# Two graph attention layers on one core: TensorE reports its products by drains instead of by its matmuls

## The chip, the cores and the metric

One core of a Trainium2 chip runs the whole program. The metric is the device time of one execution in microseconds; before the change it is 2698.01 us, the median of three runs (2697.77 to 2705.04).

## The reference

A graph has 6250 nodes of 128 numbers and 100000 edges, sorted by destination. A first layer adds up the edges' attributes per destination and passes nodes and sums through three dense layers and a layer norm. Then come two attention layers on nodes. Cut to what matters, one of them is

```
src, dst = edges plus one loop per node
xn = layernorm(x);  xp = xn + xn @ Wpos + ... ;  q, k, v = xp @ Wq, xp @ Wk, xp @ Wv   (8 heads of 16)
att   = clip(sum(q[dst] * k[src], per head) / 4)
ex    = exp(att - max);  alpha = ex / sum(ex over the edges of dst)
aggr  = sum over the edges of dst of v[src] * alpha
x = x + aggr @ Wo + bo
x = x + gelu(layernorm(x) @ W1 + b1) @ W2 + b2
```

Everything is float32.

## The kernel before

The edges' sums and the dense layers run first, some 540 us, and the change doesn't touch them. Then each of the two attention layers runs a loop over edges and, beside it, the update of nodes whose edges are already added up (`Updates`).

*The loop.* Edges are cut into steps of 128. Four steps are a quad, 16 quads a body, and a layer has 13 bodies, 208 quads. A quad passes through five engines:

- GpSimd gathers the rows of k and v for each step's sources (L2056), into eight buffers of a quad each; a buffer is free once VectorE has weighed the messages from it (semaphore `msg`). The last quad of a body has two gathers in place of four.
- ScalarE builds for each step a 128x128 matrix of ones and zeros that says which edge belongs to which node of a tile (`select`, L2077 and L2082), and copies its transpose out of PSUM (`copy_t`, L2088).
- TensorE, in quad k, transposes four such matrices for quad k+4 (`transposes`, L2120), spreads the queries to the edges of quad k+2 by four products (`spread`, L2135; each runs as two passes), and adds up the messages of quad k-1 per node by four products (`sums`, L2144; two passes each). Ahead of every fourth quad it loads 16 tile numbers into registers (`load_tiles`, L2124), since the queries' addresses depend on them.
- VectorE multiplies queries and keys (L2212), reduces per head (L2226), weighs the previous quad's messages (`weigh`, L2192), makes the logits (L2235, L2236, L2241), and between these adds the four sums of quad k-2 to the table of nodes (`add`, L2184).
- ScalarE takes the exponential of the logits (L2101).

The sums have two PSUM banks, two steps in each, and are not double buffered. The first two sums of a quad wait until VectorE has taken the first two of the quad before (`added`), the last two until it has taken the last two. VectorE's additions wait for the sums: the first and second for two sums, the third and fourth for all four (`dve.wait_ge(Z.sum, (k0 + k) * QUAD + j // 2 * 2 + 2)`).

*The update.* Two tiles of nodes make a unit. A unit passes through 16 slots, one per quad, so two units are under way at a time, one in its first and one in its second 8 quads. TensorE's stages, by slot: `aggt` 2, `o` 3, `zt` 7, `up` 8, `down` 9, `xt` 12, `qkv` 13; the last two are in the first attention layer only. Most run behind the sums of their quad; `up` and `qkv` are cut in two, one half ahead of the sums (gap 0) and one behind them (gap 1). Once per 8 quads the place of the units is loaded into a register (L1705). The first unit begins in the fourth half body, and the last two of a layer, with what is left of the one before, run after the loop, when all sums are added (`rest`). The next layer's gathers wait for that.

Before the change every signal of TensorE is an update on a matmul: `selt` behind the last transpose of a quad, `qe` behind the last product of a spread, `sum` behind each of the four sums, and one behind each stage of a node update (one per chunk in `up`, one per tile in `qkv`).

Of the kernel before, what the change touches and what calls it, by code (L numbers as in the profile page):

```python
# [25 lines left out]
P = 128  # L26
N, E, D = 6250, 100000, 128
# [112 lines left out]
def gnn_kernel(nc, A, out):  # L140
# [7 lines left out]
    with ctx:  # L148
# [1624 lines left out]
        def pe_update(pe, l):  # L1773
            def transposes(u, rows, part):
                for t in range(u.t):
                    last = pe.transpose(u.bank(0)[:, t * P:(t + 1) * P], rows[:, t, :], ident[:, :])
                last.then_inc(u.sem("pe", part), 1)

            def node_product(u, weights, acts, row, *plus):

                o = u.bank(1)
                pe.matmul(o, ones_f[0:1, :], row.unsqueeze(1).to_broadcast([1, u.t, D]), start=True, stop=True)
                for a in plus:
                    pe.matmul(o, ident[:, :], a, start=False, stop=True, skip_group_check=True)
                for t in range(u.t):
                    for k, (w, act) in enumerate(zip(weights, acts)):
                        last = pe.matmul(o[:, t * P:(t + 1) * P], act[:, t * P:(t + 1) * P], w, start=False,  # L1787
                                         stop=k == len(weights) - 1, skip_group_check=True)
                return last

            def up(u, gap):
                for k in range(gap * UPS // 2, (gap + 1) * UPS // 2):
                    pe.matmul(u.chunk(k), w_up[l][:, k * P:(k + 1) * P], u["t"], start=True, stop=True).then_inc(u.sem("pe"), 1)  # L1793

            def down(u):
                return node_product(u, [w_down[l][:, k, :] for k in range(UPS)],
                                    [u["hid"][:, k * u.cols:(k + 1) * u.cols] for k in range(UPS)], rows_l[l][0:1, 1, :],
                                    *([u["x"]] if u.more else [u["x"], u["x1"]]))

            def project(u, gap):  # L1800

                for t in range(gap, min(gap + 1, u.t)):
                    o = bank[:, UPDATE_BANKS[u.b][(t + 1) % 2], 0:3 * D]
                    pe.matmul(o, u["tn"][:, t * P:(t + 1) * P], w_qkv[l + 1][:, :], start=True, stop=False)
                    pe.matmul(o, ones_3[:, :], bias_rows[l + 1][:, :], start=False, stop=True).then_inc(u.sem("pe", 1), 1)

            def stages(r, u, gap):
                if r == SLOT["up"]:
                    if gap == 0:
                        pe.wait_ge(*u.done("act", "zt_sb"))  # L1810
                    up(u, gap)
                if r == SLOT["qkv"] and u.more:
                    if gap == 0:
                        pe.wait_ge(*u.done("act", "xt_sb"))
                    project(u, gap)
                if gap == 0:
                    return
                if r == SLOT["aggt"]:
                    pe.wait_ge(*u.done("dve", "an"))
                    transposes(u, u["z"], 0)  # L1820
                if r == SLOT["o"]:
                    pe.wait_ge(*u.done("act", "aggt_sb"))
                    node_product(u, [w_o[l][:, :]], [u["t"]], rows_l[l][0:1, 0, :], u.nodes(xcur)).then_inc(u.sem("pe"), 1)
                if r == SLOT["zt"]:
                    pe.wait_ge(*u.done("act", "z0"))
                    if u.again and u.more:
                        pe.wait_ge(*u_before(u).done("dve", f"qkv{u.t - 1}"))
                    transposes(u, u["z"], 0)
                if r == SLOT["down"]:
                    pe.wait_ge(*u.done("act", f"up_sb{UPS - 1}"))  # L1830
                    if not u.more:
                        pe.wait_ge(*u.moved("x1"))
                    down(u).then_inc(u.sem("pe"), 1)
                if r == SLOT["xt"] and u.more:
                    pe.wait_ge(*u.done("act", "z1"))
                    transposes(u, u["zn"], 1)
            return stages
# [159 lines left out]
        class Attention:  # L1997

            def __init__(self):  # L2000
                self.kv_in = sems("kv_loaded", KV_QUADS)
                self.idx = sem("idx_staged")
                self.turn = sem("gather_turn")
                self.sel = sem("sel_ready")
                self.dist = sem("dist_ready")
                self.selt = sem("selt_ready")
                self.selt_sb = sem("selt_copied")
                self.qe = sem("q_spread")
                self.prod = sem("prod_ready")
                self.att = sem("att_chain")  # L2010
                self.logit = sem("logits_ready")
                self.ex = sem("exp_ready")
                self.msg = sem("msg_ready")
                self.sum = sem("summed")
                self.added = sem("added")
# [3 lines left out]

        def sums_of(j):  # L2020
            return bank[:, ATT_BANK[2] + j // 2, j % 2 * 256:j % 2 * 256 + MW]

        def run_bodies(eng, body):

# [44 lines left out]
        def act_attention(act, l):  # L2069
# [12 lines left out]
                act.activation(sel[:, r % SEL_SLOTS, :, :], dist, ACT.Relu, scale=-1.0, bias=1.0).then_inc(Z.sel, 1)  # L2082

            def copy_t(k, r):
                act.wait_ge(Z.selt, k0 + k + 1)
                if not (isinstance(k, int) and k < SELT_SLOTS):
                    act.wait_ge(Z.qe, k0 + k - SELT_SLOTS + 1)
                act.activation(sel_t[:, r % SELT_SLOTS, :, :], bank[:, ATT_BANK[0][r % 2], :].rearrange("p (j e) -> p j e", j=QUAD),  # L2088
                               ACT.Copy).then_inc(Z.selt_sb, 1)

# [21 lines left out]
        def pe_attention(pe, l):  # L2112
            k0 = l * AT_QUADS
            update = Updates(pe, l, pe_update(pe, l))
            def transposes(k, r):
                pe.wait_ge(Z.sel, k0 + k + 1)
                if not (isinstance(k, int) and k < 2):
                    pe.wait_ge(Z.selt_sb, k0 + k - 1)
                for j in range(QUAD):
                    m = pe.transpose(bank[:, ATT_BANK[0][r % 2], j * P:(j + 1) * P], sel[:, r % SEL_SLOTS, j, :], ident[:, :])  # L2120
                m.then_inc(Z.selt, 1)

            def load_tiles(step, n):
                _, tiles = nc.values_load_multi_w_load_instructions(  # L2124
# [4 lines left out]
            def spread(k, r, tiles):  # L2129

                pe.wait_ge(Z.selt_sb, k0 + k + 1)
                if not (isinstance(k, int) and k < 2):
                    pe.wait_ge(Z.prod, k0 + k - 1)
                for j in range(QUAD):
                    m = pe.matmul(bank[:, ATT_BANK[1][r % 2], j * D:(j + 1) * D], sel_t[:, r % SELT_SLOTS, j, :],  # L2135
                                  q_all[:, bass.ds(tiles[j], 1), :].rearrange("p t d -> p (t d)"), start=True, stop=True)
                m.then_inc(Z.qe, 1)

            def sums(k, r):
                pe.wait_ge(Z.msg, k0 + k + 1)  # L2140
                for j in range(QUAD):
                    if j % 2 == 0 and not (isinstance(k, int) and k < 1):
                        pe.wait_ge(Z.added, (k0 + k - 1) * QUAD + j + 2)
                    pe.matmul(sums_of(j), sel[:, r % SEL_SLOTS, j, :], msg[:, r % 2, j, :],  # L2144
                              start=True, stop=True).then_inc(Z.sum, 1)

            def body(i, first, last):
                for r in range(QUADS):
                    k = i * QUADS + r
                    if r % GROUP == 0:  # L2150
                        ahead = load_tiles((k + 2) * QUAD, (min(GROUP, QUADS - 2 - r) if last else GROUP) * QUAD)
                    if not (last and r + 4 >= QUADS):
                        transposes(k + 4, r + 4)
                    if not (last and r + 2 >= QUADS):
                        spread(k + 2, r + 2, ahead[r % GROUP * QUAD:])
                    update(i, r, 0)
                    if not (first and r == 0):
                        sums(k - 1, (r - 1) % QUADS)
                    update(i, r, 1)
            for n in range(4):  # L2160
                transposes(n, n)
            begin = load_tiles(0, 2 * QUAD)
            for n in range(2):
                spread(n, n, begin[n * QUAD:])
            run_bodies(pe, body)
            sums(AT_QUADS - 1, QUADS - 1)
            update.rest()

        def dve_attention(dve, l):
# [34 lines left out]
            def body(i, first, last):  # L2204

                for r in range(QUADS):
                    k = i * QUADS + r
                    a = att[:, r % 2, :, :]
                    s = r * QUAD % KV_SLOTS
                    dve.wait_ge(Z.qe, k0 + k + 1)  # L2210
# [141 lines left out]
```

## Time and profile before

| | before |
|---|---|
| median of three runs | 2698.01 us |
| the profiled execution | 2698.05 us |
| its span, first to last instruction | 2696.3 us |
| PE (matmuls) busy | 2131.4 us, 79% |
| PEld (weight loads) busy | 1756.8 us, 65% |
| DVE (VectorE) busy | 1981.9 us, 74% |
| ACT (ScalarE) busy | 1700.6 us, 63% |
| POOL (GpSimd) busy | 1855.8 us, 69% |
| mean granted TensorE clock | 0.932 of 2.4 GHz |

Busy shares are means over stages with different limits, so they are read by stage: the first attention layer's loop runs from about 543 to 1580 us, the second's from about 1628 to 2660 us, and both are followed by the rest of the update. Matmuls overlap: the profile gives each the time from its start to its modelled end, so the time that a row of matmuls takes is read from the distance of their starts. A bracket behind a row of the timeline is the idle time of the engine ahead of it and what ended it. Instructions of a sequencer are written with a q (PEldq is TensorE's) and don't count as busy.

### The profile page before, as it was taken

What the parts mean: (1) busy time and instruction counts of PE and PEld (TensorE: products, weight loads), DVE (VectorE), ACT (ScalarE), POOL (GpSimd) and SP (SyncE); (2) the same over time, 40 slices, a digit from 0 to 9 for tenths busy, and PEclk for the clock granted to TensorE, in tenths of its full rate; (3) what the DMA queues carried; (4) which work ended last, traced back from release to release, by engine and by line L of the source; (5) the groups of instructions that cost most, each with busy time, mean ns of one, the idle gap of its engine ahead of it and who ended that gap; (6) DMA issues with size and microseconds to landing.
All of it is one profiled execution on the core that took longest, in us unless ns stands there. A gap on an engine that the chain in (4) does not pass through costs nothing.

```text
span 2696.3 us, 60171 instructions
## 1 busy us (share of the span) xinstructions
PE 2131.4 (79%) x13853; PEld 1756.8 (65%) x13854; DVE 1981.9 (74%) x7060; ACT 1700.6 (63%) x4472; POOL 1855.8 (69%) x1968
## 2 busy tenths in 40 slices
PE   5999977766788788788887876678778788787777
PEld 5988943355676667666776654566666666666656
DVE  7898948756777778877888765677667777677765
ACT  5866646465676676676676635556666666666663
POOL 5755445477777777777777726777777777777773
PEclk9999969789989999999899997999999999999998
DMA  6876724233334434434434313333333333333332
GB/s 194 266 217 213 214 63 125 96 101 104 109 115 118 120 112 118 118 113 118 119 113 118 116 58 99 105 107 109 110 112 112 106 112 111 107 111 109 108 109 58
DMA packets 186624, 326.71 MB, mean 121 GB/s; under 512 B 38934, under 2 KB 100435, under 8 KB 186336
## 3 DMA queue, kind: packets, MB, share of 16 engines
q0 software_dynamic: 80208, 216.22, 28.2%
q1 hardware_dynamic: 105392, 106.64, 12.8%
q14 instruction: 219, 1.79, 0.2%
q8 instruction: 69, 1.13, 0.2%
q10 hardware_dynamic: 736, 0.93, 0.1%
HBM read 291.29 MB, written 20.71 MB: 116 GB/s over the span
## 4 chain that ended last, share of the span: by engine, by line
POOL 49%; issue 20%; PE 14%; DVE 8%; DMA 5%; DVEq 1%; ACT 1%; POOLq 1%; ACTq 0%; SPq 0%
POOL arena L2056 48%; PE bank L1095 7%; DMA arena<-kv_rows,idx_stage 4%; PE bank L2144 1%; PE bank L1100 1%; DVE arena L2192 1%; DVE aggregate L2184 1%; DVE bn L1518 1%; PE bank L1399 1%; POOL norm_stat L1362 1%; PE bank L1787 1%; PE bank L1404 1%; PE bank L1416 1%; ACT arena L1465 1%; DVEq L2173 0%
## 5 line engine op out<-in xcount | busy, mean ns | idle before, releaser
L2056 POOL DMA_INDIRECT arena<-kv_rows,idx_stage x1612 | 1570.8, 974 | 555.1 <-issue 475.9
L2144 PE MATMUL bank<-arena 128*128 128x136 f32 x3328 | 605.9, 314 | 244.8 <-DVE aggregate L2184 238.3
L2144 PEld LDWEIGHTS bank<-arena 128*128 128x128 f32 x3328 | 478.4, 204 | 361.0 <-DVE aggregate L2184 262.2
L2135 PE MATMUL bank<-queries,arena 128*128 x3328 | 492.2, 294 | 154.1 <-DVE arena L2212 150.7
L2212 DVE TENSOR_TENSOR arena<-bank,arena 128x512 f32<-128x512 f32 x416 | 287.0, 690 | 432.9 <-DMA arena<-kv_rows,idx_stage 362.4
L2184 DVE TENSOR_TENSOR aggregate<-bank,aggregate 128x136 f32 x1664 | 491.6, 295 | 105.6 <-issue 44.2
L2135 PEld LDWEIGHTS bank<-queries,arena 128*128 128x128 f32 x3328 | 435.9, 204 | 199.0 <-issue 197.1
L2077 ACT ACTIVATE arena<-iota_n,at_negdst 128x128 f32<-128x128 f32 x1664 | 528.0, 395 | 3.5 <-DMA queries<-arena 1.8
L2101 ACT ACTIVATE arena<-arena 128x32 f32<-128x32 f32 x416 | 93.3, 224 | 437.5 <-DVE arena L2241 272.7
L2120 PE MATMUL bank<-ident,arena 128*128 128x128 f32 x1664 | 274.4, 291 | 61.7 <-issue 33.5
L2192 DVE TENSOR_TENSOR arena<-arena 128x512 f32<-128x512 f32 x416 | 284.0, 683 | 16.9 <-ACT arena L2101 16.9
L2226 DVE TENSOR_REDUCE arena<-arena 128x32 f32<-128x512 f32 x416 | 281.2, 676 | 0.2
L2082 ACT ACTIVATE arena<-arena 128x512 f32<-128x512 f32 x416 | 262.1, 630 | 14.7
L2120 PEld LDWEIGHTS bank<-ident,arena 128*128 128x128 f32 x1664 | 207.5, 150 | 92.1 <-issue 62.1
L1841 ACT ACTIVATE arena<-bank 128x256 f32<-128x256 f32 (+1 forms) x225 | 84.2, 377 | 282.3 <-PE bank L1787 188.8
L1095 PE MATMUL bank<-arena 128*128 128x128 f32 x1952 | 244.9, 285 | 21.4 <-DVE aggregate L1148 12.6
L2088 ACT ACTIVATE arena<-bank 128x512 f32<-128x512 f32 x416 | 244.4, 587 | 17.5 <-issue 9.5
L1095 PEld LDWEIGHTS bank<-arena 128*128 128x128 f32 x1952 | 235.1, 200 | 24.7 <-issue 22.2
L1050 POOL TENSOR_SCALAR arena<-iota_n,arena 128x128 f32<-128x128 f32 x120 | 103.3, 873 | 101.0 <-PE bank L1095 92.8
L1027 ACT ACTIVATE arena<-iota_n,arena 128x128 f32<-128x128 f32 x488 | 148.7, 387 | 17.7 <-DVE arena L582 17.7
L1035 ACT ACTIVATE arena<-arena 128x512 f32<-128x512 f32 x122 | 76.7, 631 | 86.6 <-PE bank L1095 86.6
L1793 PE MATMUL bank<-arena,w_up 128*128 128x256 f32 (+1 forms) x400 | 111.8, 409 | 1.5 <-ACT arena L1841 0.4
(329 smaller groups left out, 2682.2 us busy)
## 6 DMA issues: line engine op xcount, KB each, us to landing
arena<-in_edge_attr_dram SPq DMA_DIRECT2D x244, 256.0 KB, 3.6
arena<-kv_rows,idx_stage POOLq DMA_INDIRECT x1612
kv_rows<-arena SPq DMA_DIRECT2D x12, 512.0 KB, 3.8
kv_rows<-arena SPq DMA_DIRECT2D x24, 256.0 KB, 2.4
queries<-in_x_dram SPq DMA_DIRECT2D x12, 256.0 KB, 3.6
arena<-in_x_dram SPq DMA_DIRECT2D x12, 256.0 KB, 4.0
x_rows<-arena SPq DMA_DIRECT2D x12, 256.0 KB, 3.0
x_stream<-arena SPq DMA_DIRECT2D x12, 256.0 KB, 2.3
```

What stands on the lines that cost most here:

```text
L1095: last = pe.matmul(bank[:, 4 + s, 0:P], es_attr[:, h, s, j, :], es_sel[:, h, s, j, :], start=j == 0, stop=j == ES_SUB - 1)
L2056: pool.indirect_dma_start(kv[:, n, :], None, kv_dram[l], bass.IndirectOffsetOnAxis(idx_stage[:, half % 2, n:n + 1], 0)).then_inc(Z.kv_in[s ...
L2077: m = act.activation(dist[:, j, :], iota_n[:, :], ACT.Abs, bias=at_negdst[:, bass.ds(step + j, 1)])
L2082: act.activation(sel[:, r % SEL_SLOTS, :, :], dist, ACT.Relu, scale=-1.0, bias=1.0).then_inc(Z.sel, 1)
L2088: act.activation(sel_t[:, r % SELT_SLOTS, :, :], bank[:, ATT_BANK[0][r % 2], :].rearrange("p (j e) -> p j e", j=QUAD), ACT.Copy).then_inc( ...
L2120: m = pe.transpose(bank[:, ATT_BANK[0][r % 2], j * P:(j + 1) * P], sel[:, r % SEL_SLOTS, j, :], ident[:, :])
L2135: m = pe.matmul(bank[:, ATT_BANK[1][r % 2], j * D:(j + 1) * D], sel_t[:, r % SELT_SLOTS, j, :], q_all[:, bass.ds(tiles[j], 1), :].rearrang ...
L2144: pe.matmul(sums_of(j), sel[:, r % SEL_SLOTS, j, :], msg[:, r % 2, j, :], start=True, stop=True).then_inc(Z.sum, 1)
L2184: dve.tensor_tensor(a, sums_of(j), a, ALU.add).then_inc(Z.added, 1)
L2192: dve.tensor_tensor(msg[:, r % 2, :, 0:D].rearrange("p j (h c) -> p j h c", h=HEADS), kv[:, s:s + QUAD, D:2 * D].rearrange("p j (h c) -> p ...
L2212: dve.tensor_tensor(prod[:, r % 2, :, :], bank[:, ATT_BANK[1][r % 2], :].rearrange("p (j d) -> p j d", j=QUAD), kv[:, s:s + QUAD, 0:D], AL ...
L2226: dve.tensor_reduce(a[:, 0, :], prod[:, r % 2, :, :].rearrange("p j (h c) -> p (j h) c", h=HEADS), AX_X, ALU.add).then_inc(Z.att, 1)
```

## The change

TensorE's matmuls of the attention layers no longer update semaphores. In their place stands a drain, an instruction of the engine's sequencer, that does it. In the loop there are two per quad: one behind transposes and spread together, with a new semaphore `ahead` that takes the place of `selt` and `qe`, and one behind the four sums, which adds 4 to `sum` at once. In the update there is one per stage; `up` and `qkv` have one for each of their two parts. Ahead of the loop the four first transposes have a drain each and the first two spreads one together. The waits of ScalarE and VectorE on `selt` and `qe` become waits on `ahead`, with the counts that `turned_by` and `spread_by` give.

```
 def transposes(u, rows, part):
     for t in range(u.t):
-        last = pe.transpose(u.bank(0)[:, t * P:(t + 1) * P], rows[:, t, :], ident[:, :])
-    last.then_inc(u.sem("pe", part), 1)
+        pe.transpose(u.bank(0)[:, t * P:(t + 1) * P], rows[:, t, :], ident[:, :])
+    pe.drain().then_inc(u.sem("pe", part), 1)
...
 def up(u, gap):
     for k in range(gap * UPS // 2, (gap + 1) * UPS // 2):
-        pe.matmul(u.chunk(k), w_up[l][:, k * P:(k + 1) * P], u["t"], start=True, stop=True).then_inc(u.sem("pe"), 1)
+        pe.matmul(u.chunk(k), w_up[l][:, k * P:(k + 1) * P], u["t"], start=True, stop=True)
+    pe.drain().then_inc(u.sem("pe"), UPS // 2)
...
+AHEAD = 5
+PASSES = AHEAD + AT_QUADS - 2
+def passed_by(l, i):
+    return l * PASSES + AHEAD + 1 + i
+def spread_by(l, k):
+    return l * PASSES + AHEAD if isinstance(k, int) and k < 2 else passed_by(l, k - 2)
+def turned_by(l, k):
+    return l * PASSES + 1 + k if isinstance(k, int) and k < 4 else passed_by(l, k - 4)
...
 def copy_t(k, r):
-    act.wait_ge(Z.selt, k0 + k + 1)
     if not (isinstance(k, int) and k < SELT_SLOTS):
-        act.wait_ge(Z.qe, k0 + k - SELT_SLOTS + 1)
+        act.wait_ge(Z.ahead, spread_by(l, k - SELT_SLOTS))
+    act.wait_ge(Z.ahead, turned_by(l, k))
...
 def sums(k, r):
...
-        pe.matmul(sums_of(j), sel[:, r % SEL_SLOTS, j, :], msg[:, r % 2, j, :],
-                  start=True, stop=True).then_inc(Z.sum, 1)
+        pe.matmul(sums_of(j), sel[:, r % SEL_SLOTS, j, :], msg[:, r % 2, j, :], start=True, stop=True)
+    pe.drain().then_inc(Z.sum, QUAD)
...
     if not (last and r + 2 >= QUADS):
         spread(k + 2, r + 2, ahead[r % GROUP * QUAD:])
+        pe.drain().then_inc(Z.ahead, 1)
```

`node_product` (the stages `o` and `down`) and `project` (`qkv`) change in the same way.

## Rows read from the trace of the kernel before

**Rows 1.** The page: its span, and the chain that ended last by engine.

```profile
span 2696.3 us, 60171 instructions
...
POOL 49%; issue 20%; PE 14%; DVE 8%; DMA 5%; DVEq 1%; ACT 1%; POOLq 1%; ACTq 0%; SPq 0%
```

**Rows 2.** Windows: busy PE, PEld, DVE, ACT, POOL (count); clock, DMA, GB/s; both layers.

```profile
976.00:1055.00 79.00, 64.47 (x414) 53.27 (x413) 62.76 (x250) 54.19 (x144) 60.27 (x62) 0.96 0.40 116
2060.00:2139.00 79.00, 62.11 (x404) 51.40 (x404) 55.97 (x201) 52.30 (x136) 60.11 (x63) 0.98 0.38 109
```

**Rows 3.** Waits of layer 0's full stretch, 660 to 1580 us: total, times, longest.

```profile
POOL arena L2056 <- issue: 212.7, 698, 0.3
...
PE bank L2144 <- DVE aggregate L2184: 119.9, 168, 3.2
DVE arena L2212 <- DMA arena<-kv_rows,idx_stage: 115.9, 98, 2.7
```

**Rows 4.** Timeline of TensorE in layer 0: start us, us, instruction, count, idle before.

```profile
1205.35 0.73 PE L2144 MATMUL bank<-arena 128*128 128x136 f32 x4 [0.55 <-DVE aggregate L2184]
1206.01 0.69 PE L1782 MATMUL bank<-rows_l,ones_f 1*128 1x256 f32 x2
...
1207.62 0.60 PE L2120 MATMUL bank<-ident,arena 128*128 128x128 f32 x4
1208.05 1.06 PE L2135 MATMUL bank<-queries,arena 128*128 x8
1208.95 1.09 PE L2144 MATMUL bank<-arena 128*128 128x136 f32 x8
...
1210.56 0.66 PE L2120 MATMUL bank<-ident,arena 128*128 128x128 f32 x4 [0.30 <-ACT arena L2082]
...
1211.94 0.81 PE L1804 MATMUL bank<-w_qkv,arena 128*128 128x384 f32 x2
...
1212.95 0.73 PE L2144 MATMUL bank<-arena 128*128 128x136 f32 x4
```

**Rows 5.** The same timeline of TensorE at two stages of the update, up and down.

```profile
1270.19 1.13 PE L1793 MATMUL bank<-arena,w_up 128*128 128x256 f32 x4
1271.15 1.44 PE L2144 MATMUL bank<-arena 128*128 128x136 f32 x8
...
1275.75 0.69 PE L1782 MATMUL bank<-rows_l,ones_f 1*128 1x256 f32 x2
...
1278.70 0.60 PE L2120 MATMUL bank<-ident,arena 128*128 128x128 f32 x4
```

**Rows 6.** Timeline of all engines where TensorE's sequencer waits for VectorE's product.

```profile
1268.09 0.69 DVE L2212 TENSOR_TENSOR arena<-bank,arena 128x512 f32<-128x512 f32 x1 [3.18 <-issue]
...
1268.93 0.37 PE L2135 MATMUL bank<-queries,arena 128*128 x1 [1.22 <-DVE arena L2212]
```

**Rows 7.** Sequencers' instructions by line: count, ns min/median/max, first and last start.

```profile
L148 POOLq DRAIN  x1: 24035/24035/24035, 2641.5 to 2641.5; - x1
...
L2124 PEldq TENSOR_LOAD <-at_nt x106: 587/1106/1123, 549.9 to 2644.4; - x106
...
L1705 PEldq TENSOR_LOAD <-unit_base x48: 313/546/562, 669.1 to 2665.7; - x48
```

**Rows 8.** Timeline of VectorE: a heavy quad, and one with no stage.

```profile
1255.27 0.69 DVE L2212 TENSOR_TENSOR arena<-bank,arena 128x512 f32<-128x512 f32 x1 [1.11 <-DMA arena<-kv_rows,idx_stage]
...
1261.17 0.69 DVE L2212 TENSOR_TENSOR arena<-bank,arena 128x512 f32<-128x512 f32 x1
...
1271.51 0.30 DVE L2184 TENSOR_TENSOR aggregate<-bank,aggregate 128x136 f32 x1
1271.73 0.68 DVE L2212 TENSOR_TENSOR arena<-bank,arena 128x512 f32<-128x512 f32 x1
1272.38 0.30 DVE L2184 TENSOR_TENSOR aggregate<-bank,aggregate 128x136 f32 x1
...
1275.07 0.69 DVE L2212 TENSOR_TENSOR arena<-bank,arena 128x512 f32<-128x512 f32 x1
```

More of the change, by code:

```diff
@@ L1786, in node_product @@
                     for k, (w, act) in enumerate(zip(weights, acts)):
-                        last = pe.matmul(o[:, t * P:(t + 1) * P], act[:, t * P:(t + 1) * P], w, start=False,
-                                         stop=k == len(weights) - 1, skip_group_check=True)
-                return last
+                        pe.matmul(o[:, t * P:(t + 1) * P], act[:, t * P:(t + 1) * P], w, start=False,
+                                  stop=k == len(weights) - 1, skip_group_check=True)
+                pe.drain().then_inc(u.sem("pe"), 1)
             def up(u, gap):
                 for k in range(gap * UPS // 2, (gap + 1) * UPS // 2):
-                    pe.matmul(u.chunk(k), w_up[l][:, k * P:(k + 1) * P], u["t"], start=True, stop=True).then_inc(u.sem("pe"), 1)
+                    pe.matmul(u.chunk(k), w_up[l][:, k * P:(k + 1) * P], u["t"], start=True, stop=True)
+                pe.drain().then_inc(u.sem("pe"), UPS // 2)
             def down(u):
-                return node_product(u, [w_down[l][:, k, :] for k in range(UPS)],
-                                    [u["hid"][:, k * u.cols:(k + 1) * u.cols] for k in range(UPS)], rows_l[l][0:1, 1, :],
-                                    *([u["x"]] if u.more else [u["x"], u["x1"]]))
+                node_product(u, [w_down[l][:, k, :] for k in range(UPS)],
+                             [u["hid"][:, k * u.cols:(k + 1) * u.cols] for k in range(UPS)], rows_l[l][0:1, 1, :],
+                             *([u["x"]] if u.more else [u["x"], u["x1"]]))
             def project(u, gap):
@@ L1804, in project @@
                     pe.matmul(o, u["tn"][:, t * P:(t + 1) * P], w_qkv[l + 1][:, :], start=True, stop=False)
-                    pe.matmul(o, ones_3[:, :], bias_rows[l + 1][:, :], start=False, stop=True).then_inc(u.sem("pe", 1), 1)
+                    pe.matmul(o, ones_3[:, :], bias_rows[l + 1][:, :], start=False, stop=True)
+                    pe.drain().then_inc(u.sem("pe", 1), 1)
             def stages(r, u, gap):
@@ L1822, in stages @@
                     pe.wait_ge(*u.done("act", "aggt_sb"))
-                    node_product(u, [w_o[l][:, :]], [u["t"]], rows_l[l][0:1, 0, :], u.nodes(xcur)).then_inc(u.sem("pe"), 1)
+                    node_product(u, [w_o[l][:, :]], [u["t"]], rows_l[l][0:1, 0, :], u.nodes(xcur))
                 if r == SLOT["zt"]:
@@ L1832, in stages @@
                         pe.wait_ge(*u.moved("x1"))
-                    down(u).then_inc(u.sem("pe"), 1)
+                    down(u)
                 if r == SLOT["xt"] and u.more:
@@ L2005, in __init__ @@
                 self.dist = sem("dist_ready")
-                self.selt = sem("selt_ready")
                 self.selt_sb = sem("selt_copied")
-                self.qe = sem("q_spread")
+                self.ahead = sem("turned_and_spread")
                 self.prod = sem("prod_ready")
@@ L2119, in transposes @@
                 for j in range(QUAD):
-                    m = pe.transpose(bank[:, ATT_BANK[0][r % 2], j * P:(j + 1) * P], sel[:, r % SEL_SLOTS, j, :], ident[:, :])
-                m.then_inc(Z.selt, 1)
+                    pe.transpose(bank[:, ATT_BANK[0][r % 2], j * P:(j + 1) * P], sel[:, r % SEL_SLOTS, j, :], ident[:, :])
             def load_tiles(step, n):
@@ L2134, in spread @@
                 for j in range(QUAD):
-                    m = pe.matmul(bank[:, ATT_BANK[1][r % 2], j * D:(j + 1) * D], sel_t[:, r % SELT_SLOTS, j, :],
-                                  q_all[:, bass.ds(tiles[j], 1), :].rearrange("p t d -> p (t d)"), start=True, stop=True)
-                m.then_inc(Z.qe, 1)
+                    pe.matmul(bank[:, ATT_BANK[1][r % 2], j * D:(j + 1) * D], sel_t[:, r % SELT_SLOTS, j, :],
+                              q_all[:, bass.ds(tiles[j], 1), :].rearrange("p t d -> p (t d)"), start=True, stop=True)
             def sums(k, r):
@@ L2161, in pe_attention @@
                 transposes(n, n)
+                pe.drain().then_inc(Z.ahead, 1)
             begin = load_tiles(0, 2 * QUAD)
@@ L2164, in pe_attention @@
                 spread(n, n, begin[n * QUAD:])
+            pe.drain().then_inc(Z.ahead, 1)
             run_bodies(pe, body)
@@ L2209, in body @@
                     s = r * QUAD % KV_SLOTS
-                    dve.wait_ge(Z.qe, k0 + k + 1)
+                    dve.wait_ge(Z.ahead, spread_by(l, k))
                     dve.wait_ge(Z.kv_in[s // QUAD], gathered(k0 // QUADS + i, r))
```

## The prediction

> **What bounds the kernel now.** The chain of waits comes first [rows 1]: the reader is to see that GpSimd's row gathers (L2056) make up about half of it and that most of the rest is "issue", the short pauses between gathers. The windows by stage come second [rows 2]: in a stretch of 79 us, which is 16 quads of the attention loop, GpSimd issues 62 gathers whichever layer it is, so a quad costs 79/16 = 4.94 us and half a body (8 quads, one pass of a node update through its slots) 39.5 us. Third, the waits [rows 3]: in the full stretch of layer 0, VectorE waits 115.9 us for gathers to land, while GpSimd's own idle time is its 0.3 us pauses, 212.7 us. So GpSimd sets the pace, and every other engine has room as long as its own 8 quads fit into 39.5 us. TensorE's share is 64.5 of 79 us in layer 0 and 62.1 in layer 1 [rows 2], at a granted clock of 0.96 and 0.98 of the 2.4 GHz level. The question is what the drains add to TensorE and whether the sum still fits.
>
> **What the change removes and adds.** Removed: six semaphore updates by matmuls per quad (one behind the transposes, one behind the spread, four behind the sums) and those of the node update. They cost nothing today: 8 sums with four updates take 1.09 us, 8 spread passes with one take 1.06 us [rows 4], which with ends 0.28 us behind the starts is a spacing of 0.115 and 0.112 us, and the next group starts on that spacing. Added, per quad: drain A behind transposes and spread, drain B behind the sums. Added, per half body: one drain per stage of the update, two for up and two for qkv, so 9 in layer 0 and 6 in layer 1, which has no xt and qkv. That makes 16 + 9 = 25 drains per half body in layer 0 and 22 in layer 1.
>
> **The price c of one drain.** A drain that waits for the engine holds TensorE's sequencer, which today runs ahead and has the waits, address registers and loads behind it done while matmuls still run. No row shows a drain of a busy TensorE. The nearest is GpSimd's at the end, which held its sequencer for 24.0 us until the last gathers were through [rows 7]. If TensorE's does the same, c has three parts. (1) The tail: the last matmul ends 0.28 us after its start where the next one would start 0.11 us after it [rows 4], 0.16 us. (2) The sequencer's way from an idle engine to the next weight load: VectorE's product ends at 1268.78 and the first spread matmul that waits for it starts at 1268.93, with one register instruction between [rows 6], 0.15 us; behind B there are two or three such instructions, so 0.25 us. (3) The first matmul after idle time is slow: four transposes take 0.66 us instead of 0.60, four sums 0.73 [rows 4] where half of eight in a row would take 0.63, so 0.06 to 0.10 us. That is 0.41 us for A, 0.47 for B and for a stage; I take c = 0.45 us. Ends: 0, if the drain holds nothing behind it; 0.6 us, if three register instructions stand behind it and the drain itself adds a tenth.
>
> What the Trainium skill states bears on (1): by "PSUM — Partial Sum Buffer", section "Engine vs sequencer instructions", a drain waits for the engine to go fully idle, and the page advises to attach an update to the matmul itself. GpSimd's 24.0 us agree [rows 7]. A drain that only followed the queue would leave c near the lower end, which is the first rival.
>
> Two things more lose their cover, as they now stand behind a drain: the load of 16 tile numbers twice per half body (L2124, 1.106 us and 0.15 us to restart, 1.25 us each) and of the units' places once (L1705, 0.55 us with 0.2 us around it, 0.75 us) [rows 7]. Together 3.25 us; today they pass while queued matmuls run.
>
> **TensorE's half body, layer 0.** Transposes 4 x 0.11, spread 8 x 0.112, sums 8 x 0.115 us: 2.25 us per quad, 18.0 us. The update: o 1.6 us (1206.01 to 1207.62 [rows 4]); up twice 0.96 (1270.19 to 1271.15), down 2.95 (1275.75 to 1278.70) [rows 5]; qkv twice 1.0 (1211.94 to 1212.95 [rows 4]); aggt, zt and xt 0.22 each, as two transposes: 9.1 us. Drains 25 x 0.45 = 11.25 us. Loads 3.25 us. Sum 41.6 us.
>
> The second half of a quad's sums waits for VectorE's last addition, so TensorE and VectorE meet once per quad and the slower one counts. A quad without a stage costs TensorE 2.25 + 0.9 = 3.15 us. VectorE's own is 3.34 us (1271.73 to 1275.07 [rows 8]) and gets longer: its first addition now waits for all four sums and the drain, where two sums were enough. From the end of the last addition (1271.81) the four sums take 0.73 us, with drain and restart about 0.9, so it starts at 1272.7 instead of 1272.38 [rows 8], 0.3 us later: 3.65 us. VectorE's heaviest quad, with the qkv additions, takes 5.9 us (1255.27 to 1261.17 [rows 8]) against 3.15 + 1.45 = 4.6 for TensorE. So VectorE adds about 1.3 us in that quad, 0.5 to 0.75 us in the one behind it and 0.1 elsewhere, 2.1 us in all: 43.7 us. The terms hold at the full clock; at 0.96 the 27.1 us of matmuls take 1.1 us more. Low stretches may become rarer, as long waits do; I take 0.7 us. That is 44.4 us where the gathers need 39.5: 4.9 us more, in 22 half bodies (of 26, the first three have no update and one has half a unit), 108 us. The eight gather buffers don't give it back: they let GpSimd run ahead, while the layer ends when the last quad is consumed.
>
> **Layer 1.** 18.0 + update 7.4 (no xt and qkv, down 0.5 us longer by two passes for x1, as long as up's) + 22 x 0.45 + 3.25 = 38.6 us; three quads without a stage go by VectorE's 3.65, 1.5 us; clock 0.7 us: 40.8 us against 39.5, 1.3 x 22 = 29 us.
>
> **Ends of the layers.** There stages of three units follow each other without gathers, some 20 drains per layer, about half of them behind work that is waited for anyway: 5 us each, 10 us. Nothing changes before the attention layers.
>
> **Sum.** 108 + 29 + 10 = 147 us on the profiled execution's 2698.05 us (span 2696.3 [rows 1], 1.75 us around it), which is the median of the runs shown, 2698.01, to 0.04 us: 2845 us. With c = 0.3 it is 2730 us (layer 0 alone, 1.15 x 22, and 7), with 0.6 it is 3002 (8.65 x 22, 4.6 x 22 and 13).
>
> **Rivals.**
> - *The drain is hidden, not slower (2701 us).* TensorE waits for VectorE before its sums today, 119.9 us in 168 waits in the full stretch of layer 0 [rows 3], and a drain that falls into such a wait costs nothing; or it holds only its own update. The point is c = 0.25 us: 33.15 us without drains plus 25 c is then the gathers' 39.5, and GpSimd's pace holds in both layers; only the ends cost 3 us. For it: the waits are there. Against: most stand ahead of the sums, so they can cover A, hardly B and the stages.
> - *The clock goes down (3104 us).* TensorE's matmuls fill 27 of 44 us instead of 39.5, and if the granted clock falls to 0.8 on average, layer 0's matmuls take 6.8 us more per half body than at the full one (11.0 x 22 = 242 us over the gathers) and layer 1's 6.4 (7.0 x 22 = 154 us), with the ends 406 us. For it: the granted clock is under 1 in both stretches although matmuls fill four fifths of them [rows 2]. Against: today's 18% of idle time leave 0.96 [rows 2], and the new pauses are shorter than the present waits for VectorE.
> - *Faster (2688 us).* Fewer updates let TensorE's stages at the ends of the layers close up, the ends' 10 us with the other sign. It needs a gain that the spacing of 0.115 us across updates [rows 4] doesn't show, since the loop itself goes by gathers.
>
> **How the numbers follow.** Forecast case (c from 0.3 to 0.6) 0.73, hidden 0.13, clock 0.11, faster 0.03. The likeliest case's own range is 2730 to 3002 us. Reaching down to the hidden case and leaving out the clock's end, the range is 2705 to 3000 us. A measurement of this kernel can tell 0.3%, 8 us, from no change: slower 0.84, within it 0.13, faster 0.03.
>
> **What would show it.** Right: in the windows of the full stretches of layer 0, GpSimd's gathers fall well below 62 in 79 us, and it waits for VectorE's products (L2192); VectorE's wait for gathers nearly vanishes there; every drain on TensorE takes 0.2 to 0.3 us and is followed by a gap of about 0.2 us before the next weight load; the tile loads (L2124) stand in TensorE's idle time; layer 1 loses a third or less of what layer 0 loses. Wrong: gathers still 62 in 79 us, or drains of some 10 ns behind which matmuls go on at 0.11 us, or a loss that is the same in both layers.

## The result and the profile after

The changed kernel takes 2942.15 us (median of nine runs, 2928.96 to 2955.68) against 2697.61 us for the kernel before beside it: ratio 1.0905, 95% interval 1.0883 to 1.0927. It is slower by 245 us where 147 were forecast; the time lies inside the range. The profiled execution took 2952.69 us. Its page has the span and the chain of waits by engine, which answer [rows 1]:

```profile
span 2950.9 us, 61335 instructions
...
PEld 26%; issue 24%; PEldq 14%; DVE 12%; PE 10%; POOL 8%; DVEq 2%; ACT 2%; DMA 1%; ACTq 0%; SPq 0%; POOLq 0%
```

GpSimd has gone from half of the chain to 8%. TensorE, with its weight loads (PEld) and its sequencer (PEldq, in which a drain counts), is half of it now. Two windows of 16 quads each, as in [rows 2], one of each layer:

```profile
981.50:1077.00 95.50, 72.90 (x418) 56.69 (x416) 64.36 (x250) 54.84 (x144) 60.12 (x63) 0.91 0.33 97
2299.50:2390.70 91.20, 69.93 (x404) 55.94 (x404) 55.49 (x200) 52.77 (x137) 60.29 (x62) 0.89 0.33 94
```

The same 62 or 63 gathers that took 79 us now take 95.5 and 91.2. The longest waits of layer 0's full stretch answer [rows 3]:

```profile
DVE aggregate L2199 <- PEq L2157: 217.6, 156, 6.7
POOL arena L2070 <- issue: 186.2, 587, 1.7
POOL arena L2070 <- DVE arena L2207: 157.4, 85, 6.9
```

These three are from 704 us on, the start of the stretch that the table below uses. From 660 us on, where [rows 3] start, VectorE's wait for gathers is

```profile
DVE arena L2227 <- DMA arena<-kv_rows,idx_stage: 14.4, 10, 2.5
```

VectorE hardly waits for gathers any more (14.4 us, 115.9 before [rows 3]; 2.7 of the 14.4 are behind 704 us). It waits for the drain behind the sums (L2157), and GpSimd waits for VectorE's weighing (L2207) to get its buffers back. So TensorE sets the pace. Its timeline shows how, beside [rows 4, 5]:

```profile
1182.50 0.66 PE L2134 MATMUL bank<-ident,arena 128*128 128x128 f32 x4 [0.30 <-issue]
1182.99 1.06 PE L2148 MATMUL bank<-queries,arena 128*128 x8
1184.28 1.19 PE L2156 MATMUL bank<-arena 128*128 128x136 f32 x8 [0.22 <-issue]
1185.68 0.69 PE L1782 MATMUL bank<-rows_l,ones_f 1*128 1x256 f32 x2 [0.21 <-issue]
...
1189.11 0.63 PE L2134 MATMUL bank<-ident,arena 128*128 128x128 f32 x4 [0.33 <-issue]
...
1192.31 0.43 PE L1776 MATMUL bank<-ident,arena 128*128 128x128 f32 x2 [0.22 <-issue]
```

A gap of 0.21 to 0.34 us stands in front of groups that followed without one. A matmul's modelled end is 0.28 us behind its start, so a gap of 0.22 means 0.50 us from start to start, 0.39 more than the usual 0.11; a gap of 0.32 means 0.49 more. Those are prices of single drains, with one and with two sequencer instructions ahead of the next matmul; with none, it is 0.25 us (0.36 from start to start). The sequencer's own instructions, as in [rows 7] (the drain behind the sums and the load of tile numbers; count, ns min/median/max):

```profile
L2157 PEldq DRAIN  x416: 747/1047/2153, 557.5 to 2915.0; - x139
...
L2137 PEldq TENSOR_LOAD <-at_nt x106: 591/1106/1121, 548.0 to 2897.1; - x106
```

For the runs below one table serves: the lengths and mean granted clocks of two full stretches, from VectorE's product of quad 32 to that of quad 200 in each layer. That is 168 quads or 21 half bodies, so a us per half body is 21 in a stretch. The lengths come from windows of each kernel's one profiled execution, like these (columns as in [rows 2]), the medians from all executions. The kernel before, layer 0 and layer 1:

```profile
706.00:1544.00 838.00, 689.31 (x4373) 577.17 (x4371) 667.03 (x2625) 576.11 (x1512) 639.35 (x653) 0.94 0.40 117
1791.00:2627.00 836.00, 659.83 (x4247) 549.93 (x4246) 587.93 (x2099) 551.54 (x1434) 637.08 (x654) 0.96 0.39 110
```

The changed kernel:

```profile
704.00:1692.00 988.00, 756.26 (x4367) 587.72 (x4365) 674.03 (x2625) 575.52 (x1512) 644.70 (x672) 0.92 0.35 101
1956.00:2871.00 915.00, 700.03 (x4244) 562.61 (x4243) 583.09 (x2100) 553.14 (x1428) 648.89 (x669) 0.93 0.36 103
```

And the run with a filler (e7), which is told further down:

```profile
704.00:1652.00 948.00, 768.15 (x4867) 605.15 (x4868) 673.01 (x2623) 575.49 (x1511) 648.54 (x671) 0.98 0.37 106
1919.00:2787.00 868.00, 706.80 (x4748) 578.78 (x4746) 584.70 (x2101) 553.39 (x1429) 654.53 (x670) 1.00 0.38 108
```

| kernel | median us | ratio to before, interval | layer 0, us (clock) | layer 1, us (clock) |
|---|---|---|---|---|
| before | 2697.6 | | 838 (0.94) | 836 (0.96) |
| after | 2942.2 | 1.0905, 1.0883 to 1.0927 | 988 (0.92) | 915 (0.93) |
| e1 no drains, signals late | 2716.5 | 1.006, 1.0037 to 1.0083 | 844 (0.95) | 843 (0.96) |
| e2 drains, signals early | 2891.9 | 1.071, 1.0682 to 1.0739 | 1004 (0.89) | 861 (0.97) |
| e3 none behind sums | 2861.7 | 1.063, 1.0586 to 1.0675 | 941 (0.93) | 883 (0.92) |
| e4 loads beside matmuls | 2834.9 | 1.0503, 1.0483 to 1.0523 | 934 (0.94) | 878 (0.94) |
| e5 none in stages | 2756.4 | 1.0208, 1.0164 to 1.0251 | 879 (0.97) | 836 (0.95) |
| e6 none behind spread | 2811.8 | 1.0413, 1.0373 to 1.0453 | 919 (0.95) | 842 (0.96) |
| e7 filler ahead of loads | 2863.7 | 1.0588, 1.0557 to 1.0618 | 948 (0.98) | 868 (1.00) |
| e8 its control | 2934.4 | 1.0849, 1.0815 to 1.0883 | 968 (0.95) | 918 (0.93) |
| e9 e4 and filler | 2795.8 | 1.0354, 1.0329 to 1.038 | 906 (0.98) | 841 (1.00) |
| e10 drains in stages only | 2755.6 | 1.02, 1.018 to 1.0219 | 884 (0.93) | 836 (0.96) |
| e11 two drains each | 3039.8 | 1.1257, 1.1226 to 1.1287 | 1025 (0.92) | 951 (0.92) |
| e12 e2 and filler | 2813.3 | 1.0404, 1.0378 to 1.043 | 929 (0.98) | 844 (1.00) |

### The profile page after: what moved, and what is told of

The parts are those of the page before. It is cut to its first block, busy times and chain, and to the rows that moved or that the text cites. A ratio compares the mean times of both kernels' runs of the same rounds, so it can differ in the third digit from the quotient of the medians.

```text
span 2950.9 us, 61335 instructions
## 1 busy us (share of the span) xinstructions
PE 2262.1 (77%) x13853; PEld 1787.8 (61%) x13854; DVE 1984.9 (67%) x7060; ACT 1705.7 (58%) x4472; POOL 1842.4 (62%) x1968
## 4 chain that ended last, share of the span: by engine, by line
PEld 26%; issue 24%; PEldq 14%; DVE 12%; PE 10%; POOL 8%; DVEq 2%; ACT 2%; DMA 1%; ACTq 0%; SPq 0%; POOLq 0%
PEld bank L2156 8%; PEld bank L2148 7%; POOL arena L2070 7%; PE bank L1095 7%; PEld bank L1787 4%; PEldq L2157 4%; PEldq L2137 3%; DVE aggregate L2199 3%; PEld bank L2134 3%; PEld bank L1793 2%; PEldq L1789 2%; PEldq L2168 1%; PE bank L1100 1%; PEld bank L1782 1%; PEldq L1807 1%
## 5 line engine op out<-in xcount | busy, mean ns | idle before, releaser
L2156 PE MATMUL bank<-arena 128*128 128x136 f32 x3328 | 572.0, 310 | 195.0 <-DVE aggregate L2199 142.6
L2156 PEld LDWEIGHTS bank<-arena 128*128 128x128 f32 x3328 | 459.1, 203 | 322.8 <-DVE aggregate L2199 164.0
L2148 PE MATMUL bank<-queries,arena 128*128 x3328 | 503.9, 301 | 27.4 <-DVE arena L2227 22.0
L2134 PE MATMUL bank<-ident,arena 128*128 128x128 f32 x1664 | 286.8, 299 | 271.3 <-ACT arena L2102 132.1
L2148 PEld LDWEIGHTS bank<-queries,arena 128*128 128x128 f32 x3328 | 462.6, 215 | 37.1 <-issue 36.6
L2134 PEld LDWEIGHTS bank<-ident,arena 128*128 128x128 f32 x1664 | 188.4, 149 | 361.1 <-issue 323.7
L2207 DVE TENSOR_TENSOR arena<-arena 128x512 f32<-128x512 f32 x416 | 284.6, 684 | 2.3 <-ACT arena L2115 2.3
L2096 ACT ACTIVATE arena<-arena 128x512 f32<-128x512 f32 x416 | 262.1, 630 | 14.7
L2102 ACT ACTIVATE arena<-bank 128x512 f32<-128x512 f32 x416 | 244.7, 588 | 34.6 <-issue 18.1
L1095 PEld LDWEIGHTS bank<-arena 128*128 128x128 f32 x1952 | 232.2, 198 | 24.8 <-issue 24.2
L1857 ACT ACTIVATE arena<-bank,b_up 128x256 f32<-128x256 f32 (+1 forms) x200 | 82.7, 467 | 176.1 <-PEq L1794 175.8
L1793 PE MATMUL bank<-arena,w_up 128*128 128x256 f32 (+1 forms) x400 | 142.7, 490 | 44.4 <-issue 40.1
```

The costliest lines, as they stand in the source:

```text
L1095: last = pe.matmul(bank[:, 4 + s, 0:P], es_attr[:, h, s, j, :], es_sel[:, h, s, j, :], start=j == 0, stop=j == ES_SUB - 1)
L2207: dve.tensor_tensor(msg[:, r % 2, :, 0:D].rearrange("p j (h c) -> p j h c", h=HEADS), kv[:, s:s + QUAD, D:2 * D].rearrange("p j (h c) -> p ...
```

## Experiments

**Is it the drain, or the later signal?** e1 takes all drains out and leaves the signals as late as they are; for the sums it is

```
-    pe.drain().then_inc(Z.sum, QUAD)
+    m.then_inc(Z.sum, QUAD)          # m is the last of the four sums
```

> The changed kernel with every one of its drains taken out and the same increment put on the last matmul ahead of it: signals stay as late and as merged as the change made them (one for turned and spread quads, four sums at once, both up chunks of a gap at once), only the drains are gone. Theory 1 (the drains hold TensorE's sequencer until its array is empty, and only their sum with the loads that they uncover lifts TensorE over the pace of the gathers): 2700 us, within 10 of the kernel before, and GpSimd no longer waits for the weighing. Rival 1 (it is the later signals: VectorE and ScalarE get four sums, or the turned quad, too late): it stays above 2850.

Measured 2716.5 us. GpSimd is 49% of the chain again:

```profile
POOL 49%; issue 20%; PE 15%; DVE 8%; DMA 3%; ACT 2%; DVEq 2%; POOLq 1%; ACTq 0%; SPq 0%
```

Rival 1 falls as the main cause, but the later signals aren't free: 16 to 20 us (0.6% by the ratio, clear of zero), which theory 1 had put within 10. e2 is the opposite, the kernel before with a bare `pe.drain()` at each place:

> The kernel before, with all its signals on the matmuls as they were, and a drain that updates no semaphore at each place where the change has one. Theory 1: as slow as the changed kernel, 2942, or up to 40 less where the earlier signals help VectorE. Rival 1 (late signals): about 2700, as the kernel before. Half and half: in the middle, near 2820.

Measured 2891.9 us: the pauses alone cost 196 us. That is 50 less than with the late signals, more than the 40 that theory 1 allowed. In the profiled executions layer 0 is 16 us longer than the changed kernel's, at a clock of 0.89, and layer 1 54 us shorter, at 0.97; so signals and clock are mixed in the 50, and e12 below parts them.

**Which drains?** e3, e5 and e6 take out one kind each, as in e1's diff.

> The changed kernel, where the four sums of a quad tell by their last matmul and no drain follows them; the drains behind the spread and in the node updates stay. Theory 1: a half body loses 8 drains of 0.39 us (3.1) and, since these drains are what stands ahead of the loads of tile numbers and unit places, up to 3.25 us of uncovered loads: 47.8 - 6.4 = 41.4 in layer 0 against the 39.5 of the gathers, and 44.6 - 6.4 = 38.2 in layer 1, below them. So about 2697 + 22 x 1.9 + some 10 at the layers' ends = 2750, and the granted clock rises. Rival 2 (each drain costs alike, 245 us over 47 a body, with no threshold): 8 of some 23.5 drains a half body are a third, so 2860.

Measured 2861.7 us, a miss for theory 1 and, by itself, rival 2's number. The trace says why. The loads of tile numbers did not come back under cover: 90 of the 106 stand directly behind the drain of a stage in the second gap, with no matmul between, 1.87 us from matmul to matmul. So it was the stages' drains that uncovered them, not those behind the sums.

> The changed kernel, where the stages of a node update tell by their last matmul; the drains behind sums and spread stay. The run without drains after the sums gave 80 us of the 137 that 8 drains of 0.39 us in 44 half bodies are, and its trace has the loads of tile numbers still behind a drain, that of a stage in the second gap (1.87 us from matmul to matmul). Theory 1: 9 stage drains of 0.47 us in a half body of layer 0 and 6 in layer 1 are 4.2 and 2.8 us, 155 us in all, with 8 at the layers' ends, and stage matmuls cover again part of the loads: between 0.58 of this and the whole, 2740 to 2850, most likely 2800; the loss in layer 0 falls more than that in layer 1. Rival 2 (each drain costs alike, 5.2 us for each of 47 a body): 15 of 47, 2864.

> The changed kernel, where the spread's last matmul tells of the turned and the spread quad, and no drain follows it; the drains behind sums and in node updates stay. Theory 1: 8 drains a half body of 0.39 to 0.49 us are 3.5 us, 154 us in all; by the share that came back without the drains after the sums (0.58) 90 us come back, 2850; the loads of tile numbers stay behind a drain, those of unit places get a cover. Rival 2 (each drain costs alike): 16 of 47, 2859. Rival 3 (behind the spread TensorE waits for VectorE's adds anyway, so these drains are hidden): 2930.

Measured 2756.4 and 2811.8 us. Without stage drains 186 us come back, 109 of them in the stretch of layer 0; theory 1 had 2740 to 2850, rival 2 had 2864. Without those behind the spread 130 come back, where 90 were expected, and rival 3, which had them hidden, falls. The loads of the units' places, 46 of 48 of them behind such a drain, are covered again. The transposes, which follow a load of tile numbers in every fourth quad, show it on the pages (busy, mean ns, then the idle time before them). The changed kernel:

```profile
L2134 PE MATMUL bank<-ident,arena 128*128 128x128 f32 x1664 | 286.8, 299 | 271.3 <-ACT arena L2102 132.1
```

e5, without drains in the stages:

```profile
L2134 PE MATMUL bank<-ident,arena 128*128 128x128 f32 x1664 | 273.8, 290 | 127.2 <-issue 52.5
```

e6, without those behind the spread:

```profile
L2134 PE MATMUL bank<-ident,arena 128*128 128x128 f32 x1664 | 280.7, 294 | 266.9 <-ACT arena L2102 131.0
```

271 us of idle time fall to 127 without the stages' drains, and hardly without those behind the spread. The page puts 132 of the 271 down to ScalarE's copy (L2102), a semaphore waited for; e5 has the same copies and loses most of the idle time, so that name isn't the cause. The three gains add up to 397 us, more than the 226 between after and e1: in layer 1 either e5 or e6 alone is enough to get back to the gathers' pace or near it (836 and 842). Rival 2, a fixed price per drain, falls. e10 has the drains of the stages alone:

> The late signals on the last matmuls, and drains in the stages of the node updates only; none behind sums and spread. Taking these drains out of the changed kernel gave 186 us. Theory 1 (a threshold: 18.0 + 9.1 + 9 x 0.47 + 3.25 for the loads + 2.1 where VectorE is late are 36.7 us a half body in layer 0, under the 39.5 of the gathers): 2716 as without drains, and some 8 at the layers' ends, 2725; up to 2745 where a clock that falls at the loads adds its 2 us a half body. Rival 2 (each drain has its price wherever it stands): 2716 + 15/47 of 226 = 2788, or 2880 with the 186 of the opposite edit.

Measured 2755.6 us, 11 past theory 1's upper end and 32 below rival 2's lower. Layer 1 is at the gathers' pace (836), layer 0 is not (884), though the sum was under that pace there. Its clock is 0.93; that single quads with a stage and an uncovered load come late, which a mean over a half body doesn't show, was not tested.

**The loads.** e4 moves three of a body's four loads of tile numbers to where matmuls are queued:

```
-if r % GROUP == 0:
+if r == 0:                            # the body's first load stays where it was
...
 spread(k + 2, r + 2, ahead[r % GROUP * QUAD:])
+if r % GROUP == GROUP - 1 and r + 1 < QUADS:
+    ahead = load_tiles((k + 3) * QUAD, (min(GROUP, QUADS - 3 - r) if last else GROUP) * QUAD)
 pe.drain().then_inc(Z.ahead, 1)
```

> The changed kernel with the same drains, but three of the four loads of tile numbers of a body are issued a quad earlier, between the spread's matmuls and the drain behind them, so that they run beside eight queued matmuls and not behind a drain with nothing queued. Theory 1: 1.5 loads a half body lose 1.25 us each of TensorE's idle time, 1.9 us, so 44 x 1.9 = 82 us less, 2860; down to 2830 where the clock comes back with it. Rival (the loads cost nothing beside the drains, since VectorE's waits set the time): 2940.

Measured 2834.9 us, 107 less with all drains kept. In the stretches 54 and 37 us went, where the loads themselves are 21 x 1.9 = 40; the clock rose by 0.02 and 0.01. So the loads cost about what was put on them; that the rest in layer 0 is the clock's is likely, not shown. The profiled execution took 2862 us at a mean clock of 0.916, as one other did at 0.915, while four took 2830 to 2835 us at 0.930 to 0.933: in this kernel 27 us go with that step of the clock.

**The clock.** A stretch of the changed kernel in TensorE's timeline:

```profile
1165.41 0.73 PE L2156 MATMUL bank<-arena 128*128 128x136 f32 x4 [1.28 <-DVE aggregate L2199]
1166.63 0.73 PE L2156 MATMUL bank<-arena 128*128 128x136 f32 x4 [0.49 <-DVE aggregate L2199]
1167.68 1.08 PE L2134 MATMUL bank<-ident,arena 128*128 128x128 f32 x4 [0.32 <-issue]
1168.56 1.91 PE L2148 MATMUL bank<-queries,arena 128*128 x8
...
1172.29 0.44 PE L1776 MATMUL bank<-ident,arena 128*128 128x128 f32 x2 [0.34 <-issue]
1174.69 1.11 PE L2134 MATMUL bank<-ident,arena 128*128 128x128 f32 x4 [1.97 <-issue]
1175.60 1.92 PE L2148 MATMUL bank<-queries,arena 128*128 x8
1178.45 1.13 PE L1793 MATMUL bank<-arena,w_up 128*128 128x256 f32 x4 [0.94 <-issue]
```

The same stretch in windows (the granted clock is the third number from the end; 0.50 is 1.2 GHz, 1.00 is 2.4):

```profile
1160.00:1167.00 7.00, 4.83 (x30) 3.49 (x31) 5.27 (x21) 2.29 (x9) 3.58 (x5) 1.00 0.45 133
1168.00:1170.50 2.50, 2.47 (x12) 2.18 (x10) 2.43 (x9) 1.88 (x6) 1.90 (x2) 0.50 0.36 105
1171.00:1174.00 3.00, 1.38 (x10) 0.94 (x9) 0.33 (x1) 0.38 (x1) 2.39 (x3) 1.00 0.43 126
1174.60:1177.50 2.90, 2.81 (x12) 2.53 (x12) 2.72 (x10) 1.76 (x5) 1.16 (x2) 0.50 0.31 93
```

Twice the clock is at 1.2 GHz behind a time in which TensorE waited: once 1.28 and 0.49 us for VectorE, once 1.97 us behind the drain of a stage with a load. The eight passes of the spread take 1.92 us there, 1.06 at 2.4 GHz. The chain of waits goes through this load and both spreads, so they are on the path. e7 tests whether work in the pauses at the loads keeps the clock up; the work is without use:

```
     pe.wait_ge(Z.selt_sb, k0 + k - 1)
+if n is not None:     # in every fourth quad; the load stood ahead of the waits
+    for j in range(12):
+        pe.transpose(bank[:, ATT_BANK[0][r % 2], j % QUAD * P:(j % QUAD + 1) * P], sel[:, r % SEL_SLOTS, j % QUAD, :], ident[:, :])
+    tiles = load_tiles(n[0], n[1])
 for j in range(QUAD):
```

> The changed kernel, where the waits ahead of a quad's transposes come before the load of tile numbers, and twelve transposes into the bank that the real ones fill right afterwards are issued between waits and load: work without use that keeps TensorE busy while its sequencer loads (12 x 0.11 = 1.3 us at full rate). Theory 2 (the pauses at the loads are what sends the clock down, and the half-rate stretches behind them are the missing part of the forecast): half-rate time falls from 157 and 130 us a layer toward the 99 and 61 of the kernel before, about 110 us of it, half of which lengthens the path: 2890 or less, though TensorE does more. Rival 4 (the clock doesn't hang on these pauses, or does not matter): 2942, or more by the part of the filler that the load doesn't hide.

e8 is the same without the two lines of the filler:

> The control of the run with the filler: the waits ahead of a quad's transposes come before the load of tile numbers, and nothing is put between. Theory 1: the pause is the same and the waits cost nothing more, 2942 within 15, half-rate time as in the changed kernel. If ScalarE's copy ends late, the load that stood beside this wait comes behind it: up to 44 x 2 x 0.3 = 26 us more, 2970.

Measured 2863.7 us with the filler and 2934.4 for the control without it. TensorE does twelve matmuls more in every fourth quad, and the kernel is 71 us faster than its control, 78 faster than the changed one. Where the sequencer loads, the filler runs, and the spread behind it keeps its 1.06 us:

```profile
1132.36 1.50 PE L2136 MATMUL bank<-ident,arena 128*128 128x128 f32 x12 [0.32 <-issue]
1133.70 0.62 PE L2139 MATMUL bank<-ident,arena 128*128 128x128 f32 x4
1134.15 1.06 PE L2154 MATMUL bank<-queries,arena 128*128 x8
```

The clock rises to 0.98 and 1.00, and the stretches are 40 and 47 us shorter than the changed kernel's (20 and 50 shorter than the control's, in whose profiled execution layer 0 had a clock of 0.95, so single executions differ here). From the windows, half-rate time is (1 - clock) x 2 x length: 158 and 128 us after, 38 and next to none with the filler. The Trainium skill, "TensorE: Matmul & The Clock Gate", section "Terms", puts the penalty at about half of that time, here an estimate of 124 us for the 248 that went. Measured are 87 between the stretches. In the half-rate stretches TensorE is idle for a part; how much of them lay off the path was not measured.

So work in these pauses keeps the clock up. That the pauses at the loads of tile numbers are by themselves what lowers it is not shown: e6 keeps these loads uncovered, 1.87 us from matmul to matmul, and by the same formula has 92 and 67 us at half rate, no more than the kernel before (101 and 67). Which of the pauses, and how many together, send the clock down stays open.

> The changed kernel with all its drains, with both remedies at once: three of the four loads of tile numbers of a body beside the spread's matmuls, and ahead of the fourth, at the body's start, the twelve transposes without use. Theory 2 (drains of 0.25 to 0.49 us are the smaller half; uncovered loads and the clock that falls behind them are the other): the run with the loads beside matmuls alone came to 2835, with 123 and 106 us at half rate in 168 quads of each layer; that brings back about half of it, 95 us of the 114 and more on the path over a whole layer: 2750, between 2730 and 2790. Rival 4 (the drains' own pauses send the clock down as well): the half-rate time stays above 80 us a layer, and it takes 2810 or more.

This kernel has e4's diff, and e7's at the body's start alone. Measured 2795.8 us. The clock is up as theory 2 had it, so rival 4 falls on its own sign, but the time is 6 us above theory 2's range. Layer 1 is nearly at the gathers' pace (841); layer 0 stays 68 us over it, 3.2 us a half body, with drains and the loads of places still there.

**The drain by itself.**

```
+pe.drain()
 pe.drain().then_inc(...)
```

> The changed kernel with a second drain, without a semaphore, ahead of each of its drains: 47 more a body, some 1220 in all. Theory 1 (TensorE sets the time in both layers, so each further pause is paid in full): each takes the 0.10 us from a drain's end to the next instruction of the sequencer, or a little more, 120 to 150 us, 3075; more where the clock falls further. Rival 5 (the drain itself is cheap and hidden in waits for VectorE, and only loads and clock count): under 2990.

Measured 3039.8 us, 98 more, under theory 1's 120 to 150: a second drain costs less than was put on it. In its timeline the gaps are 0.07 us wider than after's:

```profile
1183.31 0.63 PE L2138 MATMUL bank<-ident,arena 128*128 128x128 f32 x4 [0.39 <-issue]
...
1188.48 0.73 PE L2138 MATMUL bank<-ident,arena 128*128 128x128 f32 x3 [0.42 <-issue]
```

The reader is to see 0.39 where the changed kernel has 0.30 to 0.33; from matmul to matmul the median step is 73 ns (600 to 673). Layer 0 has 21 x 25 = 525 drains in its stretch, layer 1 462; at 73 ns they make 38 and 34 us, and the stretches grew by 37 and 36. A part of that growth can be the clock's, which is 0.01 lower in layer 1; but most of the pause added on TensorE is paid, so TensorE is the bound in both layers, and rival 5 falls.

> The kernel before with its own early signals, drains without a semaphore at the places of the change, and the waits and the twelve transposes without use ahead of each load of tile numbers. Beside the changed kernel with the same filler (2864) it differs by the signals alone, at a clock that the filler holds up in both. Theory 2: the bare drains alone came to 2892 with 225 and 55 us at half rate; half of the 240 with matmuls in it comes back but for some 20: 2795, so that later signals cost 50 to 70 once TensorE sets the time. If the early signals were worth nothing: 2864.

Measured 2813.3 us, 50 less than e7, at the same clocks: 19 us of it in layer 0's stretch and 24 in layer 1's. So later signals cost 50 us once TensorE sets the time, at the lower end of what was expected, and 16 to 20 while the gathers do.

## Why the prediction was right, and by how much wrong

- **Bound and threshold: right.** TensorE's half body went over the gathers'; the drain's pause is the cause (e1, e2), each pause counts (e11), and the "hidden" rival falls. The gathers, GpSimd's wait for the weighing and VectorE's vanished wait came as announced. The range is another matter: it was drawn for the drain's price, which came out near its middle, and that it was wide enough for what the clock added is luck.
- **Price of a drain: about right.** Mostly 0.39 us behind the spread and 0.39 to 0.49 behind sums and stages, against 0.41 and 0.47; 0.25 behind 114 of the 416 drains of the sums, which have a stage's matmul next and no instruction of the sequencer between. The loads in TensorE's idle time came as forecast (1.87 us from matmul to matmul with the drain, 1.76 beyond the usual 0.11, against 1.25 + 0.45). Which drain uncovers them the prediction did not ask; e3 and e5 say the stages'.
- **The drain's duration as a sign: wrong.** It said 0.2 to 0.3 us; the records have 0.75 to 2.15 for L2157, since the sequencer reaches the drain while its matmuls still run; it ends some 0.02 us behind the last one's modelled end. The price stands in the gaps. The prediction's own row of GpSimd's drain pointed that way: its 24.0 us run beside the last gathers, and on to 2665.6 us, 8.9 behind the end of the last one. The Trainium skill, "Perfetto Trace Analysis", section "Sequencer-only Instruction (DRAIN, etc)", states that the profiler reports only an instruction's execution, without its wait on semaphores; in these rows the wait for queued matmuls is inside the reported time.
- **The step that failed: the clock's term.** It took 0.7 us a half body, 31 us in 44, and said that low stretches may become rarer. They became more: half-rate time went from 101 and 67 us in the stretches before (the same formula) to 158 and 128. By the medians the filler gave 71 us against its control and 78 against the changed kernel; with 12 for the 0.98 that is left in layer 0 (27 us of matmuls x 0.02 x 22) the clock cost an estimated 83 to 90 us. So the term was some 50 to 60 us too small, of the 98 that are missing between 147 and 245. The rival on the clock held the direction (it had 0.8, measured are 0.92 and 0.93). Its argument against itself, that new pauses are shorter than the present waits, overlooked the 1.6 to 2.0 us behind drain and load: the present waits are 0.7 us on average (119.9 us in 168 [rows 3]).
- **Layer 1's share: wrong.** A third or less of layer 0's loss was announced; its stretch lost 79 us where layer 0's lost 150. With the filler, so with the clock held up in both, it is 32 and 110, less than a third.
- **VectorE's later start: about right.** e12 against e7 gives 19/21 = 0.9 us a half body for later signals in layer 0 and 24/21 = 1.1 in layer 1. The terms of 2.1 and 1.5 us hold besides what VectorE needs with early signals too: 1.3 in the quad with qkv's additions, and 0.2 (3.34 against 3.15) in each of layer 1's three quads without a stage. That leaves at most 0.8 and some 0.9 for the later start.
- **Ends of the layers: too small.** From quad 200 of layer 0 to the first product of layer 1 it took 95.1 us before and 113.7 after; from quad 200 of layer 1 to the end 69.2 and 79.4 (VectorE's products in the two traces). That is 28.8 us, of which eight quads each at the stretches' loss (7 and 4) are loop: some 18 us against 10, 8 of the 98.
- **Not settled:** clock and ends leave some 30 to 40 of the 98 us. With the filler the stretches lose 110 and 32 us, 5.2 and 1.5 a half body; less some 0.5 for the clock in layer 0, that is 4.7 and 1.5 where the terms without the clock made 4.2 and 0.6, so the rest is in both layers and more of it in layer 1. These runs don't assign it to a term.

## What to carry to other kernels

A drain on TensorE cost 0.25 to 0.49 us of its own here, and beside that it uncovered what the sequencer had done while queued matmuls ran: look first at which register loads stand behind it, then at what the longer pauses do to the granted clock. A signal on the last matmul makes no such pause (e1, 16 to 20 us in all). Budget an engine near its threshold with the clock that its new pauses will give, not with the present one. None of the variants beat the kernel before.

## What was not expected of the hardware

- Matmuls without use made the kernel faster: 71 us less for twelve transposes in every fourth quad, with the granted clock at 0.98 and 1.00 in place of 0.95 and 0.93.
- A second drain right behind a drain costs 73 ns, a fifth of what the first costs (0.39).
